# PV of a group placed directly behind the scores of another group, with the turn, the copy and the product of the row factors moved along

## What was changed

On TensorE, turn_norm goes from step 1 to step 3 of each group of four, and values (PV) from ahead of the projection of step 3 to behind the scores of the next step 0. VectorE's take_norm goes from step 2 to the head of the following step 0, its take_o from the end of step 0 to the head of step 2. GpSimd's take_o goes from behind the split of step 1 to ahead of the split of step 3. The partial output projections of the last batch move with them.

```diff
@@ -425,15 +425,15 @@
                         spread_norm(t, -1, NC - 1)
                     if s % 4 == 0 and s >= 4 and t.cur:
                         spread_norm(t, 0, s // 4 - 1)
+                    if s in (3, 7) and t.prev:
+                        take_o(t, -1, NC - 2 + s // 4)
+                    if s in (11, 15) and t.cur:
+                        take_o(t, 0, s // 4 - 2)
                     split_probs(t, s)
                     if s == 3 and later(t, 2):
                         layernorm(t, 2)
                     if s == 7 and t.nxt:
                         scale_adj(t)
-                    if s in (1, 5) and t.prev:
-                        take_o(t, -1, NC - 2 + s // 4)
-                    if s in (9, 13) and t.cur:
-                        take_o(t, 0, s // 4 - 2)
                     if s == 11 and t.nxt:
 
                         pool.wait_ge(pj_hi, 4 * t.batch(1) + 4)
@@ -764,6 +764,14 @@
 
             def slot(t):
                 for s in range(H):
+                    if s in (0, 4) and t.prev:
+                        take_norm(t, -1, NC - 2 + s // 4)
+                    if s % 4 == 0 and s >= 8 and t.cur:
+                        take_norm(t, 0, s // 4 - 2)
+                    if s in (2, 6) and t.prev:
+                        take_o(t, -1, NC - 2 + s // 4)
+                    if s % 4 == 2 and s >= 10 and t.cur:
+                        take_o(t, 0, s // 4 - 2)
                     if t.prev and s in (10, 12):
                         residual(t, (s - 10) // 2)
                     if s == 1 and t.cur:
@@ -776,10 +784,6 @@
                         invert(t, 0, s // 4)
                     if s % 4:
                         logit_rows(t, (s + 3) // 4, *LOGITS[s % 4])
-                    if s == 2 and t.prev:
-                        take_norm(t, -1, NC - 1)
-                    if s % 4 == 2 and s >= 6 and t.cur:
-                        take_norm(t, 0, s // 4 - 1)
                     if later(t, 2):
                         if s == (5 if t.first else 0):
                             for u in range(NU):
@@ -794,10 +798,6 @@
                             check_adj(t)
                         if s == 14:
                             test_rows(t)
-                    if s in (0, 4) and t.prev:
-                        take_o(t, -1, NC - 2 + s // 4)
-                    if s % 4 == 0 and s >= 8 and t.cur:
-                        take_o(t, 0, s // 4 - 2)
                     if s == 0 and t.prev:
                         take_probs_t(t, -1, NC - 1)
                     if s % 4 == 0 and s >= 4 and t.cur:
@@ -1054,29 +1054,29 @@
                         turn_probs(t, -1, NC - 1)
                     if s % 4 == 0 and s >= 4 and t.cur:
                         turn_probs(t, 0, s // 4 - 1)
-                    if s == 1 and t.prev:
+                    if s == 3 and t.prev:
                         turn_norm(t, -1, NC - 1)
-                    if t.cur and s >= 4 and s % 4 == 1:
+                    if t.cur and s >= 4 and s % 4 == 3:
                         turn_norm(t, 0, s // 4 - 1)
                     if later(t, 2) and s in turn_h_steps(t):
                         turn_h(t, 2, turn_h_steps(t).index(s))
-                    if s == 3 and t.prev:
-                        values(t, -1, NC - 1)
-                    if t.cur and s >= 4 and s % 4 == 3:
-                        values(t, 0, s // 4 - 1)
 
                     project(t, s)
                     if s % 4 == 0:
                         scores(t, s // 4 + 1)
+                    if s in (0, 4) and t.prev:
+                        values(t, -1, NC - 2 + s // 4)
+                    if t.cur and s >= 8 and s % 4 == 0:
+                        values(t, 0, s // 4 - 2)
                     if t.nxt and s == 13:
                         row_test(t)
                     if t is second and s in range(WO_STEP, WO_STEP + NC):
                         turn_last_weights(s - WO_STEP)
 
-                    if t is last and s in (13, 15):
-                        project_last(t, 0, s // 15)
-                    if t is tail and s in (4, 5):
-                        project_last(t, -1, NC - 6 + s)
+                    if t is last and s == 14:
+                        project_last(t, 0, 0)
+                    if t is tail and s in (0, 4, 5):
+                        project_last(t, -1, (1, 2, 3)[s and s - 3])
 
             run(pe, slot)
```

## The program it belongs to

```python
h = jnp.maximum(_layernorm(x, axis=-1), 0.0)
q, k, v = (split_heads(h @ W.T) for W in (Wq, Wk, Wv))
a = jnp.einsum('bhnd,bhmd->bhnm', q, k) * D ** (-0.5) + (adj + adj)[:, None]
row_nonzero = jnp.any(a != 0, axis=-1, keepdims=True)
a = jnp.where(row_nonzero, a, -jnp.inf)
p = jax.nn.softmax(a, axis=-1)
p = jnp.where(jnp.isnan(p), 0.0, p)
o = jnp.einsum('bhnm,bhmd->bhnd', p, v)
return x + o.transpose(0, 2, 1, 3).reshape(B, N, D) @ Wo.T
```

## Where the time went without the edit

| | |
|---|---|
| median of 3 runs | 1088.05 us |
| the runs | 1087.0, 1088.05, 1090.36 us |
| profiled execution, own time | 1090.96 us |
| its span | 1089.2 us |
| mean granted TensorE clock | 0.987 of full speed |
| transposing DMA queue, share of 16 engines | 89.0% |

### Its profile

The page is one execution under the profiler, slowest core; times in us unless marked ns, Lnnn a source line. Parts: engine busy times, 40 slices in busy tenths (PEclk is TensorE's granted clock), DMA queues, the critical chain, the costliest instruction groups (busy, mean ns, idle before and its releaser), DMA issues.

```text
span 1089.2 us, 34209 instructions
## 1 busy us (share of the span) xinstructions
PE 996.3 (91%) x11596; PEld 657.4 (60%) x11596; DVE 921.3 (85%) x3218; ACT 937.2 (86%) x3025; POOL 887.8 (82%) x1064
## 2 busy tenths in 40 slices
PE   6888999999999999999999899999999999999976
PEld 5556665556666556666565666556666655666632
DVE  6778898888888888889888889888888988888883
ACT  3499888889888888988888988888998889898993
POOL 1278888889888889888888888888988888898885
PEclk9889999999999999999999999999999999999989
DMA  6079999898899999998999999999999998999886
GB/s 232 20 146 159 175 181 173 171 176 167 170 177 178 166 173 169 172 178 179 181 162 174 156 179 177 182 167 168 175 167 181 174 177 163 174 169 156 156 165 141
DMA packets 569582, 182.62 MB, mean 168 GB/s; under 512 B 542784, under 2 KB 550976, under 8 KB 569408
## 3 DMA queue, kind: packets, MB, share of 16 engines
q1 hardware_dynamic: 569408, 180.43, 89.0%
HBM read 29.36 MB, written 16.78 MB: 42 GB/s over the span
## 4 chain that ended last, share of the span: by engine, by line
PE 53%; POOL 19%; DVE 14%; issue 7%; ACT 4%; DMA 1%; POOLq 0%; DVEq 0%; SPq 0%; ACTq 0%
PE ps L953 35%; POOL p L394 9%; DVE logits L669 7%; PE ps L1025 7%; PE ps L971 5%; POOL xn L374 4%; PE ps L999 3%; PE ps L836 2%; DVE some L687 2%; ACT probs L488 2%; POOL o_lo L416 2%; POOL rstd L368 2%; ACT p L501 2%; POOL norm L403 2%; DVE norm_t L706 1%
## 5 line engine op out<-in xcount | busy, mean ns | idle before, releaser
L394 POOL TENSOR_TENSOR p<-probs,p 128x512 f16<-128x512 f32 x512 | 591.7, 1160 | 145.0 <-ACT p L501 142.1
L488 ACT ACTIVATE probs<-logits,row_min 128x256 f32<-128x256 f32 x1024 | 508.7, 502 | 1.7 <-DVE row_min L669 1.7
L669 DVE CUSTOM_DVE_ANT_0 logits<-ps,adj_s,sigma 128x256 f32<-128x256 f32 x1024 | 434.8, 476 | 60.1 <-PE ps L971 60.1
L501 ACT ACTIVATE p<-probs 128x512 f16<-128x512 f32 x512 | 318.6, 622 | 0.0
L953 PE MATMUL ps<-ht_hi,w_hi 128*128 128x256 f16 x1024 | 280.4, 274 | 1.2 <-DVE q_lo L731 1.2
L953 PE MATMUL ps<-ht_lo,w_hi 128*128 128x256 f16 x1024 | 279.7, 273 | 0.0
L953 PE MATMUL ps<-ht_hi,w_lo 128*128 128x256 f16 x1024 | 279.6, 273 | 0.0
L488 ACT ACTIVATION_READ_ACCUMULATOR probs<-logits,row_min 128x1 f32 x1024 | 200.5, 196 | 0.0
L1025 PE MATMUL ps<-pt,v_hi 128*32 128x256 f16 x2048 | 97.8, 278 | 57.2 <-DVE norm_t L706 49.6
L953 PEld LDWEIGHTS ps<-ht_hi,w_hi 128*128 128x128 f16 x1024 | 100.3, 98 | 28.2 <-issue 13.1
L1025 PEld LDWEIGHTS ps<-pt,v_hi 128*32 128x32 f16 x2048 | 52.2, 96 | 100.6 <-issue 100.5
(11 more groups left out here) (84 smaller groups left out, 1718.5 us busy)
## 6 DMA issues: line engine op xcount, KB each, us to landing
xs<-in_x SPq DMA_DIRECT2D x32, 512.0 KB, 4.7
out<-xs SPq DMA_DIRECT2D x64, 256.0 KB, 2.5
adj_raw<-in_adj SPq DMA_DIRECT2D x32, 256.0 KB, 3.1
pt<-p SPq DMA_TRANSPOSE x512, 3.3
w_nat<-in_L_gnn_Wq SPq DMA_DIRECT2D x1, 1024.0 KB, 6.2
w_nat<-in_L_gnn_Wk SPq DMA_DIRECT2D x1, 1024.0 KB, 8.7
w_nat<-in_L_gnn_Wv SPq DMA_DIRECT2D x1, 1024.0 KB, 10.9
w_nat<-in_L_gnn_Wo SPq DMA_DIRECT2D x1, 1024.0 KB, 12.9
```

The lines of the kernel that those rows point to most:

```text
L394: g.tensor_tensor(p16[:, c % 2, k, 1], probs[:, h % 4].rearrange("p u n -> p (u n)"), p16[:, c % 2, k, 0], ALU.subtract).then_inc(p_split, 1)
L488: e = a.activation(probs[:, h % 4, u, :], logits[:, h % 4, u, :], ACT.Exp, bias=row_min[:, t.par(d), u, h:h + 1], scale=-1.0, accum_out=ro ...
L501: a.activation(p16[:, c % 2, k, 0], probs[:, h % 4].rearrange("p u n -> p (u n)"), ACT.Copy)\
L669: v.tensor_tensor_reduce(out=logits[:, h % 4, u, :], in0=ps[:, S_BANK + h % HC, N * u:N * u + N], in1=adj_s[:, t.par(d), u, :], scale=sigm ...
```

## A guess before measuring

TensorE was taken to set the pace; 60 us of waits and about 13 us of switches made 73 us gross, a third given back left 1088 - 48 = 1040 us, range 1015 to 1074 us.

## Measured

The edit saved 5.4% of the run time.

The changed kernel takes 1029.91 us (1029.81 to 1030.06, 4 runs) against 1088.22 us of the kernel before (1087.0 to 1090.36, 4 runs). The ratio is 0.9462, with a 95% interval of 0.9446 to 0.9479: 58.3 us faster. The span of the profiled execution went from 1089.2 to 1028.3 us, 60.9 us less.

What follows compares the result with a forecast made beforehand.

Steps and rivals of the forecast that it cites:

- The path: TensorE sets the pace, busy 996.3 of the 1089.2 us span; its 93 us idle are mostly waits on row factors.
- The two waits: TensorE's waits for norm_t before PV (49.6 us) and norm before the turn (10.3 us) all but go: 60 us.
- The switch: PV no longer interrupts TensorE's projection, saving some 0.1 us for each of 128 groups: about 13 us.
- A third given back: Of 73 us gross a third is lost to close ScalarE and VectorE, the DMA queue and new GpSimd waits.
- The buffer of turned probabilities: Later PV frees it about 0.4 us later than the next-but-one group's splits want; the double buffer should absorb that.
- The way to the other side: take_o ahead of GpSimd's split holds GpSimd 0.4 us per group, 51 us stall, about 1110 us; chance of slower 0.08.

## Looking back

### Why the prediction was right, and where a size was off

Main cause: TensorE no longer waits, ahead of PV, for VectorE's copy of the turned row factors. That wait was 49.6 us in all and is 1.3 us now. With that copy alone put ahead of the step's logit rows, and PV, the turn and GpSimd left alone, the kernel took 1049.99 us against 1088.0 us: 38 of the 58 us.

- **The path.** The prediction took TensorE for the pacing engine and its idle time for what can be won. That held: TensorE's idle time fell by 44.9 us and its busy time by 16.0 us, which is the span's whole 60.9 us. The engine was 91% busy before and is 95% busy now.
- **The two waits, 60 us expected.** For norm_t 49.6 us became 1.3 us, for norm 10.3 us became 0.2 us, because the copy is over 1.5 us before PV starts, in the median of the groups. The 10.3 us for norm was not a fixed size, though: with the copy alone moved it grew to 24.2 us, since TensorE came sooner to the turn. The turn's move two steps down therefore takes away more than the trace of before showed. Of the 20 us between that kernel and the changed one, some 6 to 7 us are the switch (next point). That the rest, 13 to 14 us, is mostly this wait of 24.2 us, less the new one of 12.5 us for o_lo, fits these numbers but was not run by itself.
- **The switch, 13 us expected.** This is the term that was mis-sized. Projection, scores and PV use the array in different shapes (128 rows by 128 columns, 32 rows, 32 columns), and the first matmul behind a change of shape starts 0.21 us after the one ahead where others start 0.11 us apart. The Trainium skill's page "TensorEngine Tiling (Array Packing)", section Key Properties, says that a change of the tiling mode drains TensorE; the rows agree. With one matmul of the projection put between scores and PV, one change more in each group, the stretch shown has the added 0.10 us, but TensorE's busy time rose by only 8.8 us (989.1 against 980.3 us) and the kernel took 1036.86 us, 6 to 7 us more than the 1029.91 us. Multiplying one stretch by 128 was too much: in 31 groups of the changed kernel PV starts some 0.3 us and not 0.2 us behind the scores even with nothing between. TensorE's busy time did fall by 16.0 us in the change, which looks like the 13 us, but the closeness is luck: 7.8 us of fall came already with the copy alone moved, where no change of shape was saved, and the cause of these is open; the other 8.2 us fit the 8.8 us.
- **A third given back, 25 us.** In the span TensorE gained 48.3 + 10.1 us of waits and 16.0 us of busy time, 74 us, and gave back 12.5 us in the one new wait that matters, that of the output projection for the last o_lo of GpSimd, whose product and split come later. So about half of what was allowed for was given back. GpSimd's share of the chain that ended last rose from 19% to 31%, ScalarE's from 4% to 19%.
- **The buffer of turned probabilities.** It was to absorb PV's lateness of 0.4 us, a figure that no row shows. The queue of the transposing DMAs, which shows no wait for PV before, now waits for it 73 times, 0.8 us in the mean and 58.1 us in all. TensorE did not pay for that: it waited for the transposed data 5.2 us before and 3.2 us after, with the queue at 93.8% of the engines' time.
- **The way to the other side.** The prediction feared that GpSimd's split of the product, standing ahead of the split of the probabilities, would hold GpSimd up by 51 us, and gave 1110 us for it; 1088 and 51 are 1139 us, and the 29 us between are not accounted for. That did not come: GpSimd's wait for the product was 4.1 us before and is 5.9 us now. The danger lay in the reverse order. With the split of the product put behind, the kernel took 1146.08 us: the output projection waited 64.8 us for o_lo (12.5 us in the changed kernel) and the turn of the normalized rows 34.1 us for GpSimd's layer norm (1.2 us). Only ahead of the split does the late PV pay. GpSimd's move made alone on the kernel before changed nothing (ratio 1.0005, 0.9992 to 1.0017).
- **The moves belong together.** With PV alone moved, and the turn, the copy and the products left where they were, the kernel took 1114.66 us, 25 us more than before, because the norm and PV share a bank: the turn behind PV waited 89.4 us for the product.
- **What it was not.** VectorE's busy time fell by 44.8 us in one small op, some, which looked like a second source. But the two slowest kernels run had VectorE less busy still (855.1 and 856.4 us against 880.8 us), and the run with the 38 us gain kept most of the op's length. So a shorter VectorE time does not by itself make this kernel fast. Whether it has a part in the remaining 20 us is not shown, as no run changed it alone.

### What to carry to other kernels

Where an engine waits for a small result, look first at what stands ahead of that result in its producer's queue: here three logit rows ahead of a 0.41 us copy cost 38 us. A consumer moved later is only a gain if every step that shares its buffer moves with it, and if the last step of the chain still meets its own deadline; half of such a move, or one call in the wrong order, cost 25 and 58 us against the kernel before. A saving read off one stretch is not yet a saving in each group: 0.10 us for a switch made 8.8 us of TensorE's time over 128 groups and not 13, so sum over the span before counting on it.

### What the runs showed of the hardware

VectorE's op some, 8 elements in each of 128 partitions, took from 0.11 us to about 1.1 us. In the kernel before it ends when GpSimd's split ends (541.70 + 0.85 = 542.55, and 541.36 + 1.16 = 542.52):

```profile
541.36 1.16 POOL L394 TENSOR_TENSOR p<-probs,p 128x512 f16<-128x512 f32 x1 [0.50 <-ACT p L501]
...
541.70 0.85 DVE L687 SCALAR_TENSOR_TENSOR some<-row_min,some_qk 128x8 f32<-128x8 f32 x1
```

In the kernel with GpSimd's split of the product put behind its split of the probabilities, it often falls where GpSimd does nothing, here between two splits that are 1.97 us apart:

```profile
558.79 0.11 DVE L687 SCALAR_TENSOR_TENSOR some<-row_min,some_qk 128x8 f32<-128x8 f32 x1
...
559.23 1.16 POOL L394 TENSOR_TENSOR p<-probs,p 128x512 f16<-128x512 f32 x1 [1.97 <-ACT p L501]
```

It has both inputs in SBUF. The Trainium skill's page "SBUF — State Buffer", section Who interferes with whom, says that a VectorE instruction with two SBUF inputs contends with a GpSimd instruction that reads SBUF. The traces agree: 0.85 us beside a split and 0.11 us without one.

In the same kernel, TensorE's wait of 2.03 us for o_lo was followed by a lower granted clock. The stretches are start:end, length, busy time and count of each engine, then the granted clock, the DMA share and GB/s:

```profile
541.40:543.50 2.10, 0.08 (x1) 0.01 (x1) 0.55 (x2) 2.10 (x10) 2.02 (x4) 1.00 1.04 194
543.50:545.00 1.50, 1.48 (x6) 0.52 (x6) 0.46 (x1) 1.50 (x6) 1.50 (x3) 0.80 0.96 185
545.00:547.00 2.00, 2.00 (x33) 0.99 (x36) 0.14 (x1) 1.24 (x5) 2.00 (x3) 0.50 0.05 9
547.00:548.00 1.00, 1.00 (x24) 0.65 (x16) 1.00 (x5) 0.00 (x0) 0.96 (x1) 0.59 0.00 0
548.00:550.00 2.00, 2.00 (x15) 1.17 (x12) 0.58 (x3) 1.29 (x4) 0.00 (x0) 1.00 0.30 61
```

TensorE was idle from 541.5 to 543.5, and from 545 to 547 it ran at 0.50, the 1.2 GHz level, though it was busy all of that time; the scores' matmuls took 0.42 us there and 0.28 us at the full clock. Over the whole span the mean clock was 0.954 against the changed kernel's 0.983, and TensorE's busy time 1014.2 against 980.3 us. So part of the 116 us by which that kernel is slower is TensorE's longer busy time at the lower clock, 33.9 us in all with the same instructions, and not the waits themselves.
